# Layer 0's query and key projection in two units instead of one, and a new order of the work on all engines

### Which function is being tuned?

```python
norm = 1.0 / np.sqrt(KEY_DIM)                      # 16 heads of 8
Q = jnp.einsum('bsd,hdk->hbsk', q, W_query)
K = jnp.einsum('bsd,hdk->hbsk', q, W_key)
V = jnp.einsum('bsd,hdv->hbsv', q, W_val)
scores = norm * jnp.einsum('hbqk,hbnk->hbqn', Q, K)
attn = jax.nn.softmax(scores, axis=-1)
heads = jnp.einsum('hbqn,hbnv->hbqv', attn, V)
out = jnp.einsum('hbqv,hve->bqe', heads, W_out)
...
x = x + _L0_attn_ref(_layernorm(x), ...)           # the code above
x = x + _L0_ffn_ref(_layernorm(x), ...)            # 8 experts of 128 -> 512 -> 128, all computed, gated by entmax
x = x + _L1_attn_ref(_layernorm(x), ...)           # 16 heads with rotary embedding
x = x + _L1_ffn_ref(_layernorm(x), ...)            # silu(gate) * up, hidden 384, int32 weights
```

### Which lines change?

`P0qk` becomes `P0k` and `P0q`, each in a bank of its own, with a semaphore for each side; the key side comes first. The low parts follow one by one. The addition that makes the first keys' `pack` of sequence 0 (`k00`) goes from ScalarE to VectorE. All tables of slots and banks are replaced; `WARM_AT` has 60 entries instead of 65. Cut to its core (tables of which nothing is shown are new as well):

```diff
-    (0, 0): [450, 482, 525, 619, 716, 721, 826, 856],
+    (0, 0): [430, 441, 446, 505, 598, 741, 778, 847],
...
-SINGLE_AT = {('P0x', 0): 243, ('P0qk', 0): 291, ('P0v', 0): 326, ('q00', 0): 367, ('q01', 0): 390, ('k00', 0): 399, ('q03', 0): 408,
-    ('k03', 0): 423, ('k01', 0): 434, ('k02', 0): 466, ('q02', 0): 498, ('P0x', 1): 508, ('P0qk', 1): 551, ('m00', 0): 586,
+SINGLE_AT = {('P0x', 0): 231, ('P0k', 0): 279, ('P0q', 0): 297, ('P0v', 0): 314, ('k00', 0): 332, ('q00', 0): 352, ('q01', 0): 370,
+    ('q03', 0): 379, ('k01', 0): 390, ('k03', 0): 402, ('k02', 0): 414, ('q02', 0): 462, ('P0x', 1): 472, ('P0v', 1): 521,
+    ('P0k', 1): 539, ('m00', 0): 557, ('P0q', 1): 566, ('m01', 0): 658, ('m02', 0): 833, ('m03', 0): 922, ('m00', 1): 1091,
...
-    ('F1', 1): 5692, ('Fd', 0): 5711, ('Fd', 1): 5764}
+    ('F0', 1): 5631, ('F2', 1): 5658, ('F1', 1): 5677, ('Fd', 0): 5696, ('Fd', 1): 5750}
...
-    (1, 0): [3625, 3629, 3734, 4057, 4138, 4268, 4451, 4456],
+    (1, 0): [3604, 3609, 3714, 4040, 4121, 4251, 4434, 4439],
...
-    (0, 1): [952, 1027, 1117, 1185, 1279, 1437, 1529, 1575],
+    (0, 1): [960, 1035, 1090, 1163, 1259, 1458, 1504, 1918],
...
-    ('M', 0): [1488, 1503],
+    ('M', 0): [1431, 1447],
...
-    ('F1', 0, 1): 5673, ('F0', 1, 0): 5701, ('F0', 1, 1): 5719, ('F1', 1, 0): 5738, ('F2', 1, 0): 5752, ('F1', 1, 1): 5766,
-    ('F2', 1, 1): 5780, ('Fd', 0, 0): 5794, ('Fd', 1, 0): 5835}
+    ('O1b', 1, 1): 5381, ('Fx', 0, 0): 5392, ('F0', 0, 0): 5452, ('J1', 1, 0): 5472, ('F0', 0, 1): 5525, ('F2', 0, 0): 5586,
+    ('F2', 0, 1): 5604, ('Fx', 1, 0): 5625, ('F1', 0, 0): 5639, ('F1', 0, 1): 5657, ('F0', 1, 0): 5685, ('F0', 1, 1): 5703,
+    ('F2', 1, 0): 5717, ('F1', 1, 0): 5731, ('F2', 1, 1): 5745, ('F1', 1, 1): 5759, ('Fd', 0, 0): 5773, ('Fd', 1, 0): 5829}
...
-WARM_AT = [38, 47, 56, 66, 75, 84, 93, 102, 112, 121, 130, 139, 148, 158, 167, 176, 185, 194, 204, 213, 222, 261, 270, 346, 662, 671,
-    680, 732, 812, 934, 943, 987, 1109, 1227, 1284, 1294, 1303, 1531, 1540, 1549, 1559, 4163, 4173, 4182, 4251, 4551, 5145, 5154,
+WARM_AT = [38, 47, 56, 66, 75, 84, 93, 102, 112, 121, 130, 139, 148, 158, 167, 176, 185, 194, 204, 213, 249, 258, 609, 618, 627, 637,
+    683, 715, 752, 762, 888, 897, 906, 1249, 1278, 1488, 1497, 4146, 4156, 4165, 4234, 5128, 5138, 5231, 5290, 5299, 5367, 5376, 5483,
...
@@ -303,7 +302,7 @@
     for work_bank in WORK_BANKS[work_unit]:
         standing[work_bank] = work_unit
 
-OPERAND = {"P0qk": "P0x", "P0v": "P0x", "P1q": "P1x", "P1k": "P1x", "P1v": "P1x", "J0": "C0", "J1": "C1", "R": "Mx", "B2": "GT"}
+OPERAND = {"P0q": "P0x", "P0k": "P0x", "P0v": "P0x", "P1q": "P1x", "P1k": "P1x", "P1v": "P1x", "J0": "C0", "J1": "C1", "R": "Mx", "B2": "GT"}
 
 
 def ready_count(name, b):
@@ -433,11 +432,11 @@
             "hidden_ready", "relu_made", "y_added", "single_ready",
             "stored")},
             **{n: [sem(f"{n}{b}") for b in range(B)] for n in (
-                "x0_loaded", "packed", "val_cleared", "top_cleared", "qk_hi_made", "qk_lo_made", "xM_lo_made",
+                "x0_loaded", "packed", "val_cleared", "top_cleared", "xM_lo_made",
                 "ent_step", "ent_root", "xF_hi_made", "gated", "x2_biased")},
             **{n: [sem(f"{n}{k}") for k in range(LOADS)] for n in ("w1_loaded", "w2_loaded")},
             "single_free": [sem(f"single_free{k}") for k in range(BANKS)],
-            "rope_made": [[sem(f"rope_made{b}{w}") for w in range(2)] for b in range(B)],
+            **{n: [[sem(f"{n}{b}{w}") for w in range(2)] for b in range(B)] for n in ("rope_made", "qk_hi_made", "rope_lo_made")},
             **{n: [[sem(f"{n}{b}{c}") for c in range(HC)] for b in range(B)] for n in ("f_tanh_made", "f_silu_made")},
             "rsum_made": [[sem(f"rsum_made{b}{c}") for c in range(TC)] for b in range(B)],
             "pack_cleared": [[sem(f"pack_cleared{l}{b}") for b in range(B)] for l in range(2)],
@@ -453,6 +452,14 @@
         def pair_banks(kind, l, b, g, p):
             return doubles[WORK_BANKS[kind, l, b, g, p][0] // PAIR][:, :].rearrange("p (j c t) -> p j c t", j=PAIR, c=TC)
 
+        def wait_low(eng, l, b, w):
+
+            if l == 0:
+                name = ("P0q", "P0k")[w]
+                eng.wait_ge(freed(name, b), freed_count(name, b))
+            else:
+                eng.wait_ge(S["rope_lo_made"][b][w], 1)
+
         def by_head(values):
             return values[:, 0:TC * H * VH].rearrange("p (h v) -> p h v", v=VH)
 
@@ -486,11 +493,10 @@
                 sp.wait_ge(S["pack_cleared"][l][b], 2)
                 for r, (q_part, k_part) in enumerate(((0, 2), (1, 2), (0, 3))):
                     if r == 0:
-                        sp.wait_ge(S["qk_hi_made"][b], 2 * l + 1)
-                    elif (l, r) == (0, 2):
-                        sp.wait_ge(freed("P0qk", b), freed_count("P0qk", b))
+                        for w in range(2):
+                            sp.wait_ge(S["qk_hi_made"][b][w], l + 1)
                     else:
-                        sp.wait_ge(S["qk_lo_made"][b], l + r)
+                        wait_low(sp, l, b, r - 1)
                     sp.dma_start(dst[r:P:4, :].rearrange("p (g w t) -> p g w t", w=2, g=HG),
                                  qk_parts[b][:, q_part:k_part + 1:k_part - q_part, :]).then_inc(S["packed"][b], 16)
 
@@ -634,9 +640,8 @@
                     for c in range(TC):
                         pe.wait_ge(S["xn_made"][n], TC * b + c + 1)
                         last = tr(o[:, c * P:(c + 1) * P], xn[b][:, c * P:(c + 1) * P], ident)
-                elif name == "P0qk":
-                    for w in range(2):
-                        last = mm(o[:, w * T:(w + 1) * T], wqk0[:, w, :], xT[b][:, :], start=True, stop=True)
+                elif name in ("P0q", "P0k"):
+                    last = mm(o[:, 0:T], wqk0[:, int(name == "P0k"), :], xT[b][:, :], start=True, stop=True)
                 elif name in ("P1q", "P1k"):
                     if b == 0:
                         pe.wait_ge(S["third_loaded"], 16)
@@ -670,10 +675,7 @@
                     w = "qk".index(kind)
                     if name in ("q00", "k00"):
                         pe.wait_ge(S["places_made"], sum(len(rows) for rows in PLACES))
-                    if (l, w) == (0, 1):
-                        pe.wait_ge(freed("P0qk", b), freed_count("P0qk", b))
-                    else:
-                        pe.wait_ge(S["qk_lo_made"][b], l + w + 1)
+                    wait_low(pe, l, b, w)
                     for n in range(2):
                         last = mm(o[:, 0:T], places[:, 2 * w + n, g, :], qk_parts[b][:, 2 * w + n, :].bitcast(F32R), start=(n == 0), stop=(n == 1))
                 elif kind == "m":
@@ -764,9 +766,10 @@
                     ready()
                     f(xT[b][:, :], o[:, 0:T])
                     f(xM_hi[b][:, :], o[:, 0:T]).then_inc(freed(name, b), 1)
-                elif name == "P0qk":
-                    ready()
-                    f(qk_parts[b][:, 0::2, :].bitcast(F32R), o[:, :].rearrange("p (w t) -> p w t", w=2)).then_inc(S["qk_hi_made"][b], 1)
+                elif name in ("P0q", "P0k"):
+                    w = int(name == "P0k")
+                    ready()
+                    f(qk_parts[b][:, 2 * w, :].bitcast(F32R), o[:, 0:T]).then_inc(S["qk_hi_made"][b][w], 1)
                 elif name == "P0v":
                     act.wait_ge(S["val_cleared"][b], 2)
                     ready()
@@ -802,7 +805,7 @@
 
             def rope_hi(b, w):
                 act.wait_ge(S["rope_made"][b][w], 1)
-                f(qk_parts[b][:, 2 * w, :].bitcast(F32R), rope[b][:, w * T:(w + 1) * T]).then_inc(S["qk_hi_made"][b], 1)
+                f(qk_parts[b][:, 2 * w, :].bitcast(F32R), rope[b][:, w * T:(w + 1) * T]).then_inc(S["qk_hi_made"][b][w], 1)
 
             def weight_high(n):
                 cols = slice(n * WCOLS, (n + 1) * WCOLS)
@@ -1037,11 +1040,15 @@
                 def ready():
                     dve.wait_ge(S["single_ready"], ready_count(name, b))
 
-                if name == "P0qk":
-                    w = step
-                    dve.wait_ge(S["qk_hi_made"][b], 1)
-                    v.tensor_tensor(qk_parts[b][:, 2 * w + 1, :].bitcast(F32R), o[:, w * T:(w + 1) * T], qk_parts[b][:, 2 * w, :],
-                                    ALU.subtract).then_inc((S["qk_lo_made"][b], freed(name, b))[w], 1)
+                if name in ("P0q", "P0k"):
+                    w = int(name == "P0k")
+                    dve.wait_ge(S["qk_hi_made"][b][w], 1)
+                    v.tensor_tensor(qk_parts[b][:, 2 * w + 1, :].bitcast(F32R), o[:, 0:T], qk_parts[b][:, 2 * w, :],
+                                    ALU.subtract).then_inc(freed(name, b), 1)
+                elif name[0] == "k":
+
+                    ready()
+                    v.tensor_scalar(by_side(int(name[1]), b, 1)[:, int(name[2]), :], o[:, 0:T], key_col, None, ALU.add).then_inc(freed(name, b), 1)
                 elif name in ("P1q", "P1k"):
```

(87 more changed lines are left out.)

### Where does the old version spend its time?

The page is one execution under the profiler, slowest core; times in us unless marked ns, Lnnn a source line. Parts: engine busy times, 40 slices in busy tenths (PEclk is TensorE's granted clock), DMA queues, the critical chain, the costliest instruction groups (busy, mean ns, idle before and its releaser), DMA issues.

```text
span 151.2 us, 3297 instructions; the slowest of 8 cores (149.8 to 151.2 us)
## 1 busy us (share of the span) xinstructions
PE 144.2 (95%) x1261; PEld 110.5 (73%) x1269; DVE 95.6 (63%) x248; ACT 85.7 (57%) x167; POOL 35.4 (23%) x42
## 2 busy tenths in 40 slices
PE   7999999999999999999999999999998999999992
PEld 2357645565599989799999999999566756547492
DVE  6625998777882511353638832943979989635782
ACT  3037997848454597356664173555467868874230
POOL 7663885005127000002173200000121000001100
DMA  4799466960000000000000032000000000000002
GB/s 125 182 273 289 155 207 104 319 259 2 0 7 0 0 0 4 0 0 4 0 0 0 4 114 96 4 0 2 0 4 0 0 0 4 0 0 4 0 0 69
DMA packets 4350, 8.45 MB, mean 56 GB/s; under 512 B 368, under 2 KB 2672, under 8 KB 4336
## 3 DMA queue, kind: packets, MB, share of 16 engines
q1 hardware_dynamic: 4336, 8.25, 18.0%
HBM read 6.41 MB, written 0.26 MB: 44 GB/s over the span
## 4 chain that ended last, share of the span: by engine, by line
PE 83%; DVE 7%; issue 5%; ACT 3%; POOLq 0%; POOL 0%; DVEq 0%; ACTq 0%
PE pair L621 19%; PE pair L581 8%; PE pair L593 8%; PE pair L571 7%; PE pair L605 5%; PE pair L558 5%; PE pair L609 5%; PE pair L606 5%; PE pair L685 3%; PE pair L678 3%; DVE top L945 2%; PE pair L644 2%; PE pair L712 2%; PE pair L639 1%; ACT probs L736 1%
## 5 line engine op out<-in xcount | busy, mean ns | idle before, releaser
L945 DVE TENSOR_REDUCE top<-pair 128x4 f32<-128x1024 f32 x32 | 38.3, 1221 | 6.5 <-PE pair L558 6.4
L736 ACT ACTIVATE hidden<-pair,second 128x256 f32<-128x256 f32 x64 | 27.4, 475 | 23.5 <-PE pair L609 22.0
L736 ACT ACTIVATE probs<-pair 128x1024 f32<-128x1024 f32 x32 | 31.9, 1025 | 5.3 <-PE pair L571 5.1
L621 PE MATMUL pair<-w,hidden 128*128 128x128 f32 x256 | 34.7, 276 | 0.0
L621 PEld LDWEIGHTS pair<-w,hidden 128*128 128x128 f32 x256 | 31.6, 191 | 0.5
L959 DVE SCALAR_TENSOR_TENSOR x<-pair,gates,x 128x128 f32<-128x128 f32 x32 | 9.8, 346 | 17.4 <-PE pair L621 16.7
L605 PE MATMUL pair<-xM_hi,w_hi 128*128 128x256 f32 x64 | 20.6, 322 | 0.0
L581 PE MATMUL pair<-warm 128*128 128x512 bf16 x57 | 18.4, 441 | 1.5 <-DVE warm L1116 1.0
L609 PE MATMUL pair<-xM_lo,w_hi 128*128 128x256 f32 x64 | 18.1, 282 | 0.0
L606 PE MATMUL pair<-xM_hi,w_lo 128*128 128x256 f32 x64 | 18.0, 282 | 0.0
L593 PE MATMUL pair<-probs,val 128*32 128x256 f32 x256 | 16.9, 385 | 0.3 <-ACT probs L736 0.2
(11 more groups left out here) (116 smaller groups left out, 177.8 us busy)
## 6 DMA issues: line engine op xcount, KB each, us to landing
w<-in_w SPq DMA_DIRECT2D x8, 512.0 KB, 8.6
pack<-qk_parts SPq DMA_DIRECT2D x6, 256.0 KB, 3.4
third<-in_third SPq DMA_DIRECT2D x1, 898.0 KB, 10.5
wgu<-in_wgu SPq DMA_DIRECT2D x1, 384.0 KB, 10.1
first<-in_first SPq DMA_DIRECT2D x1, 256.5 KB, 3.1
x<-in_x SPq DMA_DIRECT2D x2, 128.0 KB, 3.6
out<-x SPq DMA_DIRECT2D x2, 128.0 KB, 1.8
wd<-in_wd SPq DMA_DIRECT2D x1, 192.0 KB, 10.0
```

The source lines that it names most:

```text
L621: last = mm(banks[WORK_BANKS["result", b, e][0]][:, tile * P:(tile + 1) * P], hidden[:, (NCH * b + c) % RING, tile * P:(tile + 1) * P], w2 ...
L736: return nc.scalar.activation(dst, src, func, **kw)
L945: v.tensor_reduce(top[b][:, g, :, columns_of].rearrange("p c j -> p j c"), pair_banks("score", l, b, g, p), AX, ALU.max).then_inc(S["max_d ...
```

### How long did it take before?

| what | value |
|---|---|
| time, median of 3 | 153.05 us (153.03 to 153.12) |
| the profiled execution's own time | 152.98 us |
| its span, slowest core | 151.2 us (cores 149.8 to 151.2) |
| granted TensorE clock, all cores | 1.0 |
| TensorE (PE) busy | 144.2 us, 95% |
| VectorE (DVE) busy | 95.6 us, 63% |
| ScalarE (ACT) busy | 85.7 us, 57% |
| GpSimd (POOL) busy | 35.4 us, 23% |
| chain that ended last | PE 83%, DVE 7%, issue 5%, ACT 3% |

### What was expected?

The prediction took a chain started by TensorE's queue to bound the kernel up to the first scores, and a full TensorE behind. Sum: -0.43 + 0.24 = -0.2 us, giving 152.85 us, range 152.2 to 153.6.

### Faster or slower?

New time over old: 0.9939, so faster.

The kernel after takes 151.98 us (median of 12 runs, 151.51 to 152.80), the kernel before 153.03 us over its 12 runs beside them. The ratio is 0.9939, interval 0.9922 to 0.9957: 0.6% faster, or 0.93 us of 153.03. The forecast was 152.85 us with a range from 152.2 to 153.6 us: the direction was right, the size was not.

A forecast was written before the change was run, and what follows sets the result against it.

The forecast's parts named there:

- TensorE's queue and the chain to the first scores bound the start: Start, up to first scores: a chain whose start TensorE's keep-warm products set; first scores about 0.4 us sooner.
- this gain lasts to the end: Start to end: layer-1 tables 17 to 21 slots earlier throughout, 0.43 us, so the start's gain carries through.
- what follows brings only the removed waits and keep-warm products: Behind the first scores: TensorE full, 20.00 of 20.00 us between 60 and 80; moved score pair and transposes come back.
- the gain can be read off the slot tables: Layer-1 tables: 17 to 21 slots earlier at about 25 ns each, 0.43 us, said to agree with the start's gain.
- the tail loses 0.24 us because F1 is finished last: End of kernel: F1, no longer F2, finishes last, so four products instead of two follow Fd, +0.24 us.
- new waits in layer 0's attention were the danger: Layer 0's attention: new banks and VectorE order open a wait of 0.83 us, giving 153.7 us; chance of slower 0.25.
- the start's product: Ahead of the first transpose: one keep-warm product fewer moves the transpose and everything behind it up about 0.2 us.
- chain: Transpose to first scores: query low part 0.3 us sooner, a warm product out, less an added spreading unit of 0.29 us.

### Why was the prediction wrong?

The main cause of the measured gain (medians 153.03 and 151.98 us; ratio 0.9939, interval 0.9922 to 0.9957, which is 0.93 us) is the new order around layer 0's second normalisation. VectorE normalises before it takes the next maximum, and TensorE transposes those tokens at once, so that from the output projection of sequence 0 to its first hidden chunk 5.29 instead of 6.48 us pass. Of these 1.19 us, 0.25 us come back in the hidden chunks, with the work that was moved there, and 0.30 us are lost at layer 1's projections, which leaves 0.64 us. The old kernel with this order alone gained 0.35 us. The start gives 0.24 us and layer 0's attention 0.25 us, and the tail loses 0.18 us. From its first transpose (P0x) to the end the kernel takes 139.53 instead of 140.50 us. The forecast was 152.85 us.

- **That TensorE's queue and the chain to the first scores bound the start: right.** With 20 instead of 21 keep-warm products the earliest and the latest transpose of all cores came 0.21 and 0.24 us sooner; the time itself (-0.04%, interval -0.21 to +0.14%) cannot tell this from zero. The new start shortens P0x to the first score pair from 4.90 to 4.66 us, also in the old kernel; the split projection, the order of the spreading units, VectorE's addition and the keep-warm product taken out were not tried one by one. Foreseen were 0.4 us with 0.2 us of them from the product ahead of the transpose, so 0.2 us.
- **That this gain lasts to the end: right in the kernel after, but not by itself.** With only this start put into the old kernel, P0x to end was 140.47 us: the first scores of sequence 1 then waited up to 0.67 us for the transfers that make its pack. With that score pair moved behind the next value products and an exponential unit (slot 930 instead of 868; the new tables have 941), the cores without a later wait took 140.22 us, -0.28 us. The forecast named no transfer at all.
- **That what follows brings only the removed waits and keep-warm products, as TensorE is full behind it: right in part.** In the new kernel, one score pair put back ahead of the transpose of the second normalisation, with two keep-warm products in its place behind it, cost 0.39 us at the end on the fastest cores and 0.46 us in the middle. The pair alone takes 0.43 us. But a TensorE that counts as busy in full is not always at its full pace. In the hidden chunks of the old kernel two exponential units (four products each) follow each other in 0.87 us, as the second needs a bank that ScalarE empties at 53.64 us, where it starts at 53.69 us. In the new one such units stand side by side, on different rows of `pack` and with free banks, and eight products pass in 0.44 us, where four alone take 0.43 us. Before, then after (core 4; the second number is the busy time):

```profile
53.25 0.94 PE L571 MATMUL pair<-pack 32*128 32x256 f32 x8
```

```profile
53.19 0.51 PE L577 MATMUL pair<-pack 32*128 32x256 f32 x8
```

- **That the gain can be read off the slot tables (17 to 21 slots in layer 1, 0.43 us, "which agrees with the gain at the start"), so that nothing is won in layer 0 behind the first scores: this step failed.** Slot numbers order the work, and they do not show how long an engine really waits between two of them. From the first score pair to the first score pair of layer 1 the old tables have 3175 slots and the new ones 3174, so they say that nothing is won there; measured were 80.27 and 79.38 us, -0.89 us. For the start the tables were near (the first score pair 20 slots, 0.50 us sooner by them; 0.2 + 0.24 us by the traces), and that agreement was taken for a proof that nothing else was to be had. The 0.43 us are also the low end: 21 slots of 25 ns are 0.53 us. The rows to look at were there: 4.76 us between the output projection and the next transpose, in which VectorE's maximum (1.23 us) held back the normalisation by 0.76 us, TensorE waited 0.23 us, and four keep-warm products followed.
- **Where the 0.89 us came from.** The old kernel with only the order around the second normalisation changed had the new stretches to 0.01 us (3.52 and 1.77 us instead of 4.76 and 1.72), and P0x to end fell by 0.35 us on its undisturbed cores. Two keep-warm products merely taken out there gave nothing (140.50 us): TensorE then stood idle for 0.41 us until ScalarE had copied the tokens. So by the traces what sets this stretch is the chain through normalisation, transpose and copies, and the gain is that the chain is shorter and that a score pair fills its wait. With the start as well the old kernel came to 139.86 us on such cores, -0.64 us. The rest is seen in the traces and was not isolated: 0.21 us in the order of layer 0's attention (22.41 to 22.20 us), and 0.29 us from the first hidden chunk to layer 1 (51.89 us, against 52.18 us with the old order around the same moved units). Those 0.29 us are 0.59 us won up to the output projection of sequence 1, above all by the units that stand side by side, less 0.30 us lost at layer 1's projections.
- **That the tail loses 0.24 us because F1 is finished last: right, slightly large.** From the first product of Fd to the end it was 3.37 and is 3.54 us, +0.17 us. By the trace; no run isolated it.
- **That new waits in layer 0's attention were the danger: not in this kernel,** but a real one. A first try at the same order around the second normalisation, with the transpose in a bank still held by value products (0.5 us of wait) and a maxima transpose ahead of its maximum (0.3 us), took 141.00 us from P0x to end, 0.5 us more than the kernel before. The time that the forecast gave for such a wait, 153.7 us, lay above the end of its own range, 153.6 us.

So the sum had -0.43 us for all that is won, which the start's product (0.2 us) and chain (0.2 us) seemed to account for, +0.24 us for the tail and nothing for the rest of layer 0. The traces show -0.2 us for the product, -0.24 us for the chain, +0.17 us for the tail and -0.89 us for layer 0 behind the first scores. These make -1.16 us against a measured -0.93 us, inside the interval of the ratio (-0.66 to -1.19 us).

### What carries over to other kernels?

Where an in-order engine is full behind a stretch, count in that stretch every filler product and every wait, and ask for each whether the change puts useful work in its place; the position in a plan says nothing of it, and a filler removed without a replacement may only uncover the wait that it hid. A busy share of 100% can hold waits too: eight products took 0.94 us of it in one place and 0.51 us in another. A gain at the start lasts only if all that is issued next is there as early too, transfers above all. And where cores start at different moments, measure between two events of one core: here that told 0.05 us where the total times told 0.3 us.

### What did the runs show of the hardware?

The same 21 keep-warm products took 6.10 us on one core and 7.60 us on another of the same execution, though the granted clock is given as 1.00 for the whole stretch:

```profile
0.98 6.10 PE L581 MATMUL pair<-warm 128*128 128x512 bf16 x21 [0.98 <-DVE warm L1116]
```

On core 1 their weight loads come 0.43 us apart until 3.5 us, on core 4 until 6.5 us, and then twice as fast, which are the paces of 512 columns at 1.2 and at 2.4 GHz. The Trainium skill, "TensorE: Matmul & The Clock Gate", section "What's actually happening", says that the same kernel has a different number of slow products from run to run. The traces agree: core 0's first transpose came between 6.85 and 8.48 us in seven kernels with the same 21 products ahead of it. Between the cores of the one execution above it differs by 1.5 us, more than the whole effect of this change.

The three transfers that copy sequence 1's pack in layer 0 landed 2.4 to 4.6 us after their issue in the kernel after, and 2.5 to 5.0 us in the old kernel with the new start. There the wait for them was 0.67 us on one core and none on another of the same execution, and at the first scores of layer 1, with the first score pair of sequence 1 moved as well, such a wait reached 0.86 us on one core where six had none. A path that ends in such a transfer has no single length, and a schedule needs that much room.
